# Shared-expert weight pieces rewritten to bf16 in DRAM during attention, with the issue points of weight loads and of the routing steps moved

### What does this kernel compute?

```python
x = x + layernorm(lightning_attn(layernorm(x)) @ wo.T)   # 16 query heads, 4 key/value heads, decaying state
# feed-forward on xt = layernorm(x): 8 experts, 2 of them for each row, and one shared expert for all
scores = softmax(xt @ gate_w.T); _, idx = top_k(scores + gate_b, 2)
h = silu(einsum('td,eid->tei', xt, W1)) * einsum('td,eid->tei', xt, W3)
y = einsum('tei,edi,te->td', h, W2, dw)                  # dw: the two scores, 0 elsewhere
z = silu(xt @ Ws1.T) * (xt @ Ws3.T) @ Ws2.T              # the shared expert, 1,024 inner columns
x = x + layernorm(y + z)
```

### What does the change do?

Eight shared pieces (4 to 11) are copied once, DRAM to DRAM, from the f32 table into a bf16 scratch: six at the value blocks of the first three groups, two at residual tiles 3 and 7 of the projection. At the end they are loaded from that scratch. Around it, the fill steps among the first shared units are spread out (the first unit comes before the transposes of the last but one tile, the routing plan ends one unit later, and three half tiles of gathered rows instead of four are transposed among the last units), the third tile of earlier rows is normalized before the second is transposed, and the loads of tables, of query weights, of output weights and of attention outputs are issued at other steps.

```diff
 def attn_steps():
-    steps = [("L", 0), ("T", 0, 0), ("T", 0, 1), ("L", 1), ("PK", 0), ("T", 1, 0), ("T", 1, 1),
-             ("L", 2), ("T", 2, 0), ("T", 2, 1), ("L", 3)]
+    steps = [("L", 0), ("T", 0, 0), ("T", 0, 1), ("L", 1), ("PK", 0), ("L", 2),
+             ("T", 1, 0), ("T", 1, 1), ("T", 2, 0), ("T", 2, 1), ("L", 3)]
...
-    fill = [[("BA", z), ("BT", z - 1, 0), ("BT", z - 1, 1), ("LG", z - 1), ("BX", z)], [],
-            [("BT", z, 0), ("BT", z, 1), ("LG", z), ("G1", NMAIN - 1)],
-            [("G2a", NMAIN - 1), ("G2b", NMAIN - 1), ("G2c", NMAIN - 1)], [("RK", NMAIN - 1), ("G3", NMAIN - 1)]]
-    fill += [[("PJ", j) for j in range(k, min(k + 4, NS))] for k in range(0, NS, 4)]
+    fill = [[("BA", z)], [("BT", z - 1, 0)], [("BT", z - 1, 1), ("LG", z - 1), ("BX", z)], [("BT", z, 0)],
+            [("BT", z, 1), ("LG", z), ("G1", NMAIN - 1)],
+            [("G2a", NMAIN - 1), ("G2b", NMAIN - 1), ("G2c", NMAIN - 1)], [("RK", NMAIN - 1), ("G3", NMAIN - 1)],
+            [], [], [("PE",), ("PI",)]]
+    for j in range(NS):
+        fill[6 + (j + 3) // 6].append(("PJ", j)) if j < NS - 2 else fill[9].insert(j - NS + 2, ("PJ", j))
     for n in range(8):
-        fill[5 + n // 2].append(("SC", 8 * (NMAIN - 1) + n))
+        fill[7 + n // 4].append(("SC", 8 * (NMAIN - 1) + n))
...
-    fill.append([("XT", 0, 0, 0), ("XT", 0, 0, 1)])
-    fill.append([("XT", 0, 1, 0), ("XT", 0, 1, 1)])
+    fill += [[] for _ in range(len(front) - len(fill))]
+    halves = [("XT", 0, i, half) for i in range(5) for half in range(2)]
+    early = 3
+    for n in range(early):
+        fill[len(front) - early + n].append(halves[n])
...
-    mid = [("XT", 0, i, half) for i in range(2, 5) for half in range(2)]
+    mid = halves[early:]
...
+            def load_converted(piece, slot):
+                if piece == NF:
+                    g_.wait_ge(d_we.sem, d_we.at(NPC - 1))
+                row = (piece - NF) * 128
+                g_.dma_start(out=C["ring"][slot][:], in_=scr_we.ap()[row:row + 128, :]).then_inc(
+                    d_w[slot].sem, d_w[slot].up("E", piece, by=16))
...
-                    load_piece(("E", NF + i), 8, NF + i, ring_of(q))
+                    load_converted(NF + i, ring_of(q))
...
+            def convert_shared(piece):
+                row = (8 * NPC + piece) * 128
+                g_.dma_start(out=scr_we.ap()[(piece - NF) * 128:(piece - NF + 1) * 128, :],
+                             in_=wtab.ap()[row:row + 128, :]).then_inc(d_we.sem, d_we.up(piece, by=16))
...
                 elif op == "V":
+                    if step[1] < 3 and step[2] in (0, 2):
+                        convert_shared(NF + 2 * step[1] + step[2] // 2)
...
                 elif op == "BA":
                     add_residual(step[1])
+                    if step[1] in (3, 7):
+                        convert_shared(NF + 6 + step[1] // 4)
```

More of the change, by code:

```diff
@@ L154, in work_order @@
     front = [("H", "F", g, k) for g in FRONT for k in range(NF)]
-    fill = [[("BA", z), ("BT", z - 1, 0), ("BT", z - 1, 1), ("LG", z - 1), ("BX", z)], [],
-            [("BT", z, 0), ("BT", z, 1), ("LG", z), ("G1", NMAIN - 1)],
-            [("G2a", NMAIN - 1), ("G2b", NMAIN - 1), ("G2c", NMAIN - 1)], [("RK", NMAIN - 1), ("G3", NMAIN - 1)]]
-    fill += [[("PJ", j) for j in range(k, min(k + 4, NS))] for k in range(0, NS, 4)]
+    fill = [[("BA", z)], [("BT", z - 1, 0)], [("BT", z - 1, 1), ("LG", z - 1), ("BX", z)], [("BT", z, 0)],
[4 more added lines that the diff above has]
+        fill[6 + (j + 3) // 6].append(("PJ", j)) if j < NS - 2 else fill[9].insert(j - NS + 2, ("PJ", j))
     for n in range(8):
-        fill[5 + n // 2].append(("SC", 8 * (NMAIN - 1) + n))
+        fill[7 + n // 4].append(("SC", 8 * (NMAIN - 1) + n))
     for n in range(8):
         fill[n // 3].append(("SC", 16 + n))
-    fill[-1].append(("PE",))
-    fill.append([("PI",)])
-    fill += [[]] * (len(front) - 2 - len(fill))
-    fill.append([("XT", 0, 0, 0), ("XT", 0, 0, 1)])
-    fill.append([("XT", 0, 1, 0), ("XT", 0, 1, 1)])
+    fill += [[] for _ in range(len(front) - len(fill))]
[3 more added lines that the diff above has]
+        fill[len(front) - early + n].append(halves[n])
     first = []
@@ L276, in build_program @@
     scr_y = nc.dram_tensor("scr_y", [NROW, D], F32, kind="Internal")
+    scr_we = nc.dram_tensor("scr_we", [8 * 128, 4096], BF16, kind="Internal")
     scr_wq = nc.dram_tensor("scr_wq", [8 * 128, 16 * 256], BF16, kind="Internal")
@@ L304, in build_program @@
         d_xn2st = [signal(f"d_xn2st{i}") for i in range(2)]
+        d_we = signal("d_we")
         d_rt = signal("d_rt"); d_tri = signal("d_tri")
@@ L1265, in _ @@
                     load_tile(step[1] + 3)
-                elif op == "PV" and step[1] in (11, 12, 13):
-                    keep_wq(step[1] - 11)
+                elif op == "PV" and step[1] in (7, 11, 14):
+                    keep_wq((7, 11, 14).index(step[1]))
                 elif op == "PK" and step[1] + 3 < NTP:
@@ L1282, in _ @@
                         keep_wq(h // 2 + 1)
-                    if g == NMAIN - 1 and h in (2, 4, 6):
-                        load_o(h // 2 - 1)
+                    if g == NMAIN - 1 and h in (7, 9, 11):
+                        load_o((h - 7) // 2)
                 elif op == "O":
@@ L1327, in late_table @@
             def late_table(t):
[L1328 to L1331, removed]
+                if t in (0, 6):
+                    head_weights(A["wk"], wk_in, d_wk, 1 - t // 6)
+                    head_weights(A["wv"], wv_in, d_wv, 1 - t // 6)
+                elif t == 3:
                     table(gwT_s[:].rearrange("p (k e) -> p k e", k=16),
@@ L1334, in late_table @@
                     table(A["kd"][:], kdec_in.ap(), d_kd)
-                elif t == 8:
+                elif t == 14:
                     table(A["dd"][:], ddiag_in.ap(), d_dd)
-                elif t == 10:
+                elif t == 15:
                     table(A["qd"][:], qdec_in.ap(), d_qd)
@@ L1444, in _ @@
                     late_table(step[1])
-                    if step[1] in (7, 8, 9):
-                        first_wq(step[1] - 7)
+                    if step[1] in (4, 8, 11):
+                        first_wq((4, 8, 11).index(step[1]))
                 elif op == "PV":
@@ L1453, in _ @@
                     if step[1:] == (NMAIN - 1, 0):
-                        load_wo(3)
+                        load_wo(2)
                 elif op == "V":
+                    if step[1] < 3 and step[2] in (0, 2):
+                        convert_shared(NF + 2 * step[1] + step[2] // 2)
                     if step[1:] == (NMAIN - 1, 1):
-                        load_wo(2)
+                        load_wo(0)
                 elif op == "Q":
@@ L1464, in _ @@
                         first_wq(h // 2 + (3 if h % 2 else 2))
-                    if g == NMAIN - 1 and h in (2, 7):
-                        load_wo(h // 5)
+                    if step[1:] == (NMAIN - 2, 9):
+                        load_wo(3)
+                    if step[1:] == (NMAIN - 1, 2):
+                        load_wo(1)
                 elif op == "OP":
```

### Where does the old version spend its time?

How to read it: one execution, slowest core, us unless ns; L and a number is a source line. 1 busy time by engine, 2 the same in 40 slices (tenths; PEclk the granted TensorE clock), 3 DMA queues, 4 the chain that set the end, 5 groups by cost and what they waited for, 6 DMA issues and landing times.

```text
span 2135.2 us, 35759 instructions; the slowest of 8 cores (2110.0 to 2135.2 us)
## 1 busy us (share of the span) xinstructions
PE 1998.4 (94%) x12505; PEld 1074.1 (50%) x12505; DVE 818.0 (38%) x1828; ACT 634.9 (30%) x937; POOL 825.6 (39%) x691
## 2 busy tenths in 40 slices
PE   3989899999899998998999999999999999998993
PEld 2644344444344444444555555557575756643441
DVE  4655768785645566331113131101010100015462
ACT  4642333332145454210121213131212131203441
POOL 1643647474632434223232323232323222307552
PEclk8999999999999998998999999999999999999996
DMA  9982949467747668536798989999999999699997
GB/s 232 217 255 62 225 149 268 137 194 172 177 156 246 233 230 231 202 72 136 121 216 157 214 161 200 174 195 186 199 171 193 178 179 214 150 221 289 237 243 165
DMA packets 108589, 408.67 MB, mean 191 GB/s; under 512 B 30544, under 2 KB 41056, under 8 KB 72064
## 3 DMA queue, kind: packets, MB, share of 16 engines
q0 software_dynamic: 51104, 204.77, 51.6%
q1 hardware_dynamic: 57312, 201.62, 29.3%
HBM read 661.11 MB, written 119.54 MB: 366 GB/s over the span
## 4 chain that ended last, share of the span: by engine, by line
PE 75%; DMA 14%; DVE 4%; issue 2%; ACT 2%; POOL 2%; another core or an unknown queue 1%; DVEq 0%; SPq 0%; ACTq 0%; POOLq 0%
PE ps L842 31%; PE ps L876 14%; PE ps L1515 9%; PE ps L1613 9%; PE ps L1502 5%; DMA x_a<-xpre 3%; DMA y_a<-scr_y,posi_s 2%; DMA out<-y_a 2%; PE psT L887 2%; DVE mv_s L1692 2%; DMA y_b<-scr_y,posi_s 2%; DMA scr_y<-y_b 1%; DMA scr_o<-o_s 1%; DMA scr_wq<-wq_s 1%; POOL y_a L750 1%
## 5 line engine op out<-in xcount | busy, mean ns | idle before, releaser
L842 PE MATMUL ps<-xT,ring 128*128 128x512 bf16 (+3 forms) x5120 | 744.1, 306 | 5.0 <-issue 3.1
L842 PEld LDWEIGHTS ps<-xT,ring 128*128 128x128 bf16 x5120 | 439.5, 98 | 297.6 <-issue 9.7
L627 POOL DMA_INDIRECT ring<-wtab,wi_s x204 | 202.9, 995 | 597.6 <-PE ps L842 365.6
L1515 PE MATMUL ps<-xT_a,wq_s 128*128 128x512 bf16 x1024 | 234.9, 385 | 8.1 <-DMA wq_s<-wqr 7.6
L1613 PE MATMUL ps<-wo_s,o_g 128*128 128x512 bf16 x1024 | 228.8, 379 | 0.0
L876 PE MATMUL ps<-ring,h_b 128*128 128x512 bf16 x928 | 205.7, 379 | 0.6 <-DVE h_b L1091 0.6
L1091 DVE TENSOR_TENSOR h_b<-silu_t,ps 128x512 bf16<-128x512 f32 (+2 forms) x72 | 42.0, 584 | 410.1 <-PE ps L842 405.0
L1154 ACT ACTIVATE y_b<-ps,zro_s,ent_s 128x512 f32<-128x512 f32 x160 | 124.3, 777 | 228.8 <-PE ps L876 204.2
L1515 PEld LDWEIGHTS ps<-xT_a,wq_s 128*128 128x128 bf16 x1024 | 99.9, 99 | 124.3 <-issue 15.9
L1141 ACT ACTIVATE silu_t<-ps 128x512 f32<-128x512 f32 (+2 forms) x104 | 56.2, 540 | 354.6 <-PE ps L842 252.1
L1613 PEld LDWEIGHTS ps<-wo_s,o_g 128*128 128x128 bf16 x1024 | 97.8, 98 | 110.1
(11 more groups left out here) (171 smaller groups left out, 2332.4 us busy)
## 6 DMA issues: line engine op xcount, KB each, us to landing
scr_y<-y_b SPq DMA_DIRECT2D x160, 256.0 KB
wq_s<-scr_wq SPq DMA_DIRECT2D x24, 1024.0 KB, 7.4
x_a<-xpre SPq DMA_DIRECT2D x16, 1024.0 KB, 12.1
x_a<-x SPq DMA_DIRECT2D x16, 1024.0 KB, 8.9
x_t<-x SPq DMA_DIRECT2D x16, 1024.0 KB, 6.4
out<-x_t SPq DMA_DIRECT2D x16, 1024.0 KB, 6.2
out<-y_a POOLq DMA_DIRECT2D x16, 1024.0 KB, 14.9
ring<-wtab POOLq DMA_DIRECT2D x12, 1024.0 KB
```

The lines of the kernel that those rows point to most:

```text
L627: g_.indirect_dma_start(out=C["ring"][slot][:], out_offset=None, in_=wtab.ap(), in_offset=bass.IndirectOffsetOnAxis(ap=wi_s[:, j * NPC + k ...
L842: inst = t_.matmul(banks[which], wt[:, c:c + 128], moving(kind, p, k), start=(k == 0), stop=(k == 15))
L1515: inst = t_.matmul(bank[:, :], head_w(k), xT[:, k * GRP:(k + 1) * GRP], start=(k == 0), stop=(k == 15))
```

### What were the times without the change?

| what | us |
|---|---|
| time, median of 3 runs (lowest to highest) | 2185.41 (2129.23 to 2202.13) |
| the profiled execution, its own time | 2136.77 |
| its span on the slowest core | 2135.2 (cores 2110.0 to 2135.2) |
| PE busy in it | 1998.4 (94%) |
| DVE, ACT, POOL busy | 818.0, 634.9, 825.6 |
| 16 DMA engines | 408.67 MB, mean 191 GB/s |

### Did it help?

Change in run time: -0.9%.

The kernel after takes 2119.23 us in the median of 10 runs (2105.52 to 2318.92), the kernel before 2135.91 in the median of 10 (2129.23 to 2470.6; seven runs were added to the three above). The ratio is 0.991, with a 95% interval of 0.9881 to 0.994: 0.9% faster. Runs in which the cores of one die or of both showed a lower clock than the others are left out of the ratio. The profiled execution took 2119.45 us; the span of its slowest core is 2117.9 us, 17.3 less than before.

What follows compares the result with a forecast made beforehand. TensorE was taken to bound the kernel, busy 1998 us of 2135, with only idle time to win. Gains of 5 (first pass), 10 (end) and 2 (start) sum to 17 us, giving 2119 us, range 2098 to 2175.

Steps and rivals of the forecast that it cites:

- its largest term: Final tiles: eight pieces read at half the bytes shorten the transfer jam by 10 to 15 us; 10 of 14.4 gained.
- the wait ahead of the first shared unit: Before the first pass: a unit of some 7 us fills TensorE's 7.6 us wait for normalized rows; 5 us net.
- a price of the moved output weights: Output-weight loads: the prediction said only that output weights were never waited for, and gave them no term in the sum.
- the start: Start of the kernel: a gain of 2 us at most.
- the copies are free: Eight copies, some 6 us of transfer each, fall where the queues have room (DMA busy 0.25, later about 0.7).
- the strongest case against it: GpSimd's queue: copies ahead of query-weight loads each delay a block by 6 us; 50 more less 17 gives 2170 us.
- The wait for query weights: TensorE's 7.4 us wait for query weights, which the prediction left as it was.
- The upper part of the range: Whole time, up to 2175 us: allows for runs as long as 2185 and 2202, near 2170 with the same gain.

### Why was the prediction right, and where its terms were not?

The forecast was 2119 us, 17 us under the profiled time before, and 2119.23 was measured. The total is right and so is the mechanism of its largest term, but three of the terms are mis-sized and one was missing. They cancelled, so that the total fits to a fraction of a us is luck.

**Main cause, right in mechanism, mis-sized in the sum.** The kernel is faster because eight pieces of the shared expert's weights are read as bf16 instead of f32 ahead of the final tiles. The step was: this ends a jam of transfers ahead of the gathers of expert rows, shortens it by 10 to 15 us, and 10 of the 14.4 us that TensorE waited for those rows go. The jam did shorten by 13.1 us: the last store of expert rows, for which the gathers wait, landed 29.65 us after the last piece was asked for before and 16.54 after. But all 14.4 us of the wait went, and the 16 final tiles fell from 185.3 to 164.6 us on the slowest core, 20.7 us, and from 185.0 to 165.5 averaged over the cores. With the eight f32 reads put back and nothing else, that stretch was 188.7 us and the kernel took 2138.8 us, a ratio of 1.0015 to the kernel before. With the copies and the bf16 reads as the only change, it was 164.7 us on every core and the kernel took 2111.2 us, a ratio of 0.9883. So the read at the end makes the measured gain; everything else in the change has gains and losses of its own, and they add up to nothing.

The part beyond the 14.4 us goes with TensorE's clock, to which the sum gave no term. Before, the windows show 0.83 of full speed granted in 1925 to 1945 and again in 2085 to 2105 us, the two stretches with waits for expert rows; behind the longest of these waits a group of four matmuls took 1.87 us where such groups take 1.03. After, the clock is 1.00 from 1865 to 2085. The waits were 14.4 us; the slower matmuls behind them add up to an estimated 5.3 us in TensorE's timeline (1.7, 1.6 and 2.0 behind three of the four waits), most of the other 6.3. No run took the clock apart from the waits.

**Failed: the wait ahead of the first shared unit.** The step was that a unit of 7 us moved into a wait of 7.6 us gains 5 us net by the first pass. On the slowest core that stretch grew from 223.3 to 225.0 us; over all cores it fell from 218.4 to 214.7. With the old order put back into the new kernel it was 215.8 and the kernel took 2116.58 us, so that pair makes the order worth 1 us; the average of the three kernels with the new order lies 3.3 us under that of the three with the old one. The unit did fill the wait, but on the slowest core the next one reached its weights 3.08 us before they had landed, and copied rows came 5.84 us late. The prediction looked at the engine with the gap and not at when the next unit's weights come.

**Missing: a price of the moved output weights.** The step was that output weights had never been waited for, so moving their loads costs nothing. It is true that nothing waits for them, and still the four query groups grew from 400.2 to 409.5 us on the slowest core and from 395.1 to 402.0 on average. While two output-weight pieces of 2 MB each were being loaded, a 128 KB store of attention outputs needed 30.1 us to land; ScalarE waited for it, and TensorE 13.0 us behind ScalarE. With the loads of output weights and of the first attention outputs put back to their old places the groups took 397.5 us and the kernel 2112.97. Waits on the attention state of more than 10 us in sum stood on 12 of 24 cores in three kernels with the moved loads and on none of 24 in three without. The attention outputs are asked for only after these waits have ended, so the output weights are left as the cause; they were not put back alone. The times do not tell this kernel from the changed one, since their intervals overlap; the traces do.

**Small: the start.** Forecast at 2 us at most, it gave 5.9 us on average and 7.3 on the slowest core, and next to nothing (188.6 against 189.1) in the kernel with the copies alone, so it belongs to the moved third tile, tables or query weights. Which one was not tried.

**Right: the copies are free.** They were forecast to find room in the queues; the strongest case against it was that each of the eight delays a block by 6 us, some 50 us in all. With them as the only addition the query groups took 394.3 us against 395.1, and the projection 246.4 against 246.6, so that case did not come. The wait for query weights stayed, as forecast (7.4 us before, 8.1 after). The upper part of the range, made for runs as long as 2185 and 2202 us, was not needed either: ten runs of the kernel before have their median at 2135.91.

On the slowest core: -7.3 at the start, +9.3 in the query groups, +1.7 ahead of the first pass, -20.7 in the final tiles, -0.3 in the rest: -17.3 us. The forecast's gains of 2, 0, 5 and 10 in the same four places reached the same sum.

### What carries over to other kernels?

Weights that are read as f32 in a stage where the transfers set the pace are worth turning to bf16 in DRAM earlier, where the queues have room, even if they are read only once afterwards: here the copies cost nothing visible and the read at the end was worth some 20 us. When loads are moved, ask not only who waits for them but which small store shares the DMA engines with them and which engine waits for that store. And judge an added gain stretch by stretch over all cores: a total that fits can hide a loss of 9 us under a gain that was twice the forecast.

### What did the runs show of the hardware that was not expected?

- A DMA busy share of 1.0 does not fix the rate. In the 20 us from 1865 us on, with all 16 engines busy, the slowest core landed 181 GB/s in the kernel before, where the transfers made bf16 out of f32, and 351 GB/s in the kernel after, where the source was bf16. Counted at the source, the first is an estimated 325 GB/s (2.86 MB of converted weights counted twice, and 0.75 MB of stores), so by source bytes the two stretches lie within 8% of each other. The Trainium skill, "DMA: Bandwidth & Descriptors", section Specifications, puts the HBM limit for one core at about 358 GB/s. Both windows lie under it, but it was no ceiling here: the last 10 us of the second one landed 383 GB/s.
- A 128 KB store issued by SyncE, typically 8.9 us to landing, took 30.1 us in one case and 35.68 in the next behind f32 loads issued by GpSimd. The Trainium skill, "DMA: Bandwidth & Descriptors", section Issuing engines are not separate DMA queues, says that transfers started by different engines run on the same 16 DMA engines and interleave; these stores agree with the first half. Long stores alone don't make a long wait: with the copies alone one took 26.8 us, and TensorE waited at most 6.7 us on the state on that core. What else has to come together stays open.
- The cost of waiting goes on after the wait. TensorE had no work from 499.9 to 512.9 us in the last query group. The granted clock was 0.86 of full speed in the first 5 us of that, 0.50, the lower of its two levels, from 505 to 515 us, 0.78 to 520 us and 1.00 again after it; the first 16 matmuls of 128x512 behind the wait took 5.30 us, where such a group takes 3.62.
